# Reordering SyncE's issues at the change of images: store, skip-image load and half-image load

## The edit

In a period in which a chunk ends, SyncE now waits for the blend and issues the load of the new half image ahead of the edge columns, no longer at the period's end. The store of an image is issued in the period of its second chunk's blend, one period sooner. The skip image 2 is loaded in period 5 (before: 6) and the skip image 3 in period 7 of the closing step (before: period 0 of the opening step). All other engines' programs are unchanged.

```diff
@@ period(t, k, kind, r) of SyncE, after exchange(image, j, 0) @@
+                c = k - 3
+                ending = exists(kind, c) and ends(kind, c)
+                if ending:
+                    sp.wait_ge(blended, r * CHUNKS + (c % CHUNKS + 1))
+                    sp.sem_inc(stage_done, 1)
+                    if goes_on(kind, c):
+                        load_half(r + 1, c % CHUNKS)
                 c = k - 2
                 if exists(kind, c):
                     edge_columns(t, c)
...
                 if exists(kind, c):
                     edge_rows(t, c)
-                closing = kind in ("closing", "last")
-                if k == 6 and closing:
-                    load_stage(r, 2)
-                if k == 0 and kind in ("opening", "tail"):
-                    load_stage(r, 3)
+                c = k - 3
+                if ending and c % 2:
+                    store(r, c % CHUNKS // 2)
+                if k in (5, 7) and kind in ("closing", "last"):
+                    load_stage(r, k // 2)
                 if k in (6, 7) and kind in ("first", "opening"):
                     load_stage(0 if kind == "first" else r + 1, k - 6)
-                c = k - 3
-                if exists(kind, c) and ends(kind, c):
-                    sp.wait_ge(blended, r * CHUNKS + (c % CHUNKS + 1))
-                    sp.sem_inc(stage_done, 1)
-                    if goes_on(kind, c):
-                        load_half(r + 1, c % CHUNKS)
-                c = k - 4
-                if exists(kind, c) and ends(kind, c) and c % 2:
-                    store(r, c % CHUNKS // 2)
```

## The computation

```python
def step(u, _):
    ux, uy, uxx, uxy, uyy = _derivs(u)          # five clipped Sobel stencils
    g2 = ux * ux + uy * uy
    denK = jnp.maximum(1.0 + g2, EPS)
    K = jnp.clip((uxx * uyy - uxy * uxy) / (denK * denK + EPS), -5.0, 5.0)
    denH = jnp.sqrt(1.0 + g2 + EPS)
    H = ((1.0 + uy * uy) * uxx - 2.0 * ux * uy * uxy + (1.0 + ux * ux) * uyy) / (2.0 * denH ** 3 + EPS)
    H = jnp.clip(H, -5.0, 5.0)
    u = u + DT * jnp.clip(alpha * K + beta * H, -1.0, 1.0)
    return jnp.pad(u[:, :, 1:-1, 1:-1], ((0, 0), (0, 0), (1, 1), (1, 1)), mode='edge'), None
u, _ = jax.lax.scan(step, x, None, length=10)
x = 0.7 * u + 0.3 * x
x = conv2(relu(conv1(x))) + x                   # 3x3, 16 to 16 channels, with biases
```

## Baseline

| | |
|---|---|
| time, median of 3 runs | 37047.58 us (37030.91 to 37065.06) |
| the profiled execution: time, span | 37044.22 us, 37042.3 us |
| busy PE (TensorE), DVE (VectorE), ACT (ScalarE), POOL (GpSimd) | 33935.7, 32017.8, 32928.2, 21185.5 us |
| the last blend of the curvature flow starts at | 33350.7 us |
| `scale` on ScalarE (L463) | 256 times, median 1064 ns |
| `blend` on VectorE (L525, tame_stage) | 256 times, median 1220 ns |
| load of a skip image (L277) | 128 times, 1024 KB, median 6.7 us to landing |
| load of a half image (L271) | 256 times, 512 KB, median 5.1 us to landing |
| store of a blended image (L305) | 128 times, 1024 KB, median 10.1 us to landing |

### One profiled run, no edit

How to read it: one execution, slowest core, us unless ns; L and a number is a source line. 1 busy time by engine, 2 the same in 40 slices (tenths; PEclk the granted TensorE clock), 3 DMA queues, 4 the chain that set the end, 5 groups by cost and what they waited for, 6 DMA issues and landing times. The chain is left out here.

```text
span 37042.3 us, 454331 instructions
## 1 busy us (share of the span) xinstructions
PE 33935.7 (92%) x126400; PEld 23260.0 (63%) x126400; DVE 32017.8 (86%) x30550; ACT 32928.2 (89%) x33722; POOL 21185.5 (57%) x10245
## 2 busy tenths in 40 slices
PE   5999999999999999999999999999999999999999
PEld 3666666666666666666666666666666666666666
DVE  8999999999999999999999999999999999991111
ACT  5999999999999999999999999999999999993333
POOL 3666666666666666666666666666666666660000
PEclk9999999999999999999999999999999999999999
DMA  6555555555555555555555555555555555553333
GB/s 219 127 127 127 125 123 122 128 127 127 128 127 126 127 126 123 123 127 127 127 127 126 127 127 126 123 122 127 127 127 127 127 128 127 127 115 87 87 86 86
DMA packets 3056143, 4603.99 MB, mean 124 GB/s; under 512 B 2307140, under 2 KB 2307268, under 8 KB 2733380
## 3 DMA queue, kind: packets, MB, share of 16 engines
q1 hardware_dynamic: 2686276, 3247.70, 35.1%
q0 software_dynamic: 368640, 1342.34, 19.3%
HBM read 582.33 MB, written 268.44 MB: 23 GB/s over the span
## 5 line engine op out<-in xcount | busy, mean ns | idle before, releaser
L648 PE MATMUL tame_slot<-tame_split,tame_M 128*128 128x512 f32 x51200 | 15785.7, 430 | 2194.1 <-DVE tame_ux L525 1219.1
L648 PE MATMUL tame_slot<-tame_halo,tame_M 128*128 128x512 f32 x51200 | 14297.7, 401 | 0.0
L648 PEld LDWEIGHTS tame_slot<-tame_split,tame_M 128*128 128x128 f32 x51200 | 9328.8, 191 | 6940.6 <-issue 2217.8
L648 PEld LDWEIGHTS tame_slot<-tame_halo,tame_M 128*128 128x128 f32 x51200 | 9744.4, 190 | 2512.6
L375 POOL DMA_DIRECT2D tame_U<-tame_slope x2560 | 2242.8, 876 | 11277.0 <-DVE tame_slope L579 10936.8
L369 POOL TENSOR_TENSOR tame_ux<-tame_ux,tame_cross 128x1024 f32<-128x1024 f32 x2560 | 7239.1, 2828 | 434.0 <-POOL tame_ux L363 432.6
L363 POOL TENSOR_TENSOR tame_ux<-tame_ux,tame_uy 128x1024 f32<-128x1024 f32 x2560 | 6814.9, 2662 | 45.7 <-DVE tame_uy L525 45.7
L357 POOL TENSOR_TENSOR tame_split<-tame_U,tame_split 128x1024 fp32r<-128x1024 f32 x2560 | 6414.7, 2506 | 21.6 <-ACT tame_split L399 21.6
L658 PE MATMUL tame_slot<-tame_uxy,tame_unit 128*128 128x512 f32 x10240 | 5020.6, 613 | 775.8 <-ACT tame_uxy L428 714.7
L437 ACT ACTIVATE tame_slope<-tame_slope 128x2048 f32<-128x2048 f32 x2560 | 4910.3, 1918 | 234.8
L658 PEld LDWEIGHTS tame_slot<-tame_uxy,tame_unit 128*128 128x128 f32 x10240 | 1748.6, 190 | 3052.3 <-DVE tame_slot L548 1809.4
(11 more groups left out here) (75 smaller groups left out, 39521.6 us busy)
## 6 DMA issues: line engine op xcount, KB each, us to landing
tame_halo<-tame_split SPq DMA_DIRECT2D x2560, 520.0 KB
tame_U<-tame_slope POOLq DMA_DIRECT2D x2560, 512.0 KB, 6.0
tame_halo<-tame_split SPq DMA_DIRECT2D x2560, 260.0 KB
tame_halo<-tame_split SPq DMA_DIRECT2D x5120, 65.0 KB
tame_U<-in_x SPq DMA_DIRECT2D x256, 512.0 KB, 5.1
tame_stage<-in_x SPq DMA_DIRECT2D x128, 1024.0 KB, 6.7
mixed<-tame_stage SPq DMA_DIRECT2D x128, 1024.0 KB, 10.1
out<-res SPq DMA_DIRECT2D x672, 192.0 KB
```

The lines of the kernel that those rows point to most:

```text
L648: last = nc.tensor.matmul(ps[name][:, b * BANK:(b + 1) * BANK], M[0:lanes, matrix, :], rows(c, part)[:, b * y:(b + 1) * y, :], start=(n < ...
```

## Expected

The prediction took ScalarE to set the pace in the middle steps. Its terms summed as 37048 - 567 + 128 = 36609 us; it predicted 36600 us, range 36430 to 36850 us.

## On the chip

The kernel now needs 1.5% less time.

| | before | after |
|---|---|---|
| median | 37048.65 us (37030.91 to 37065.06) | 36507.72 us (36503.14 to 36509.90) |
| span of the profiled execution | 37042.3 us | 36501.2 us |

The kernel is 541 us faster, a ratio of 0.9854 (95% interval 0.9837 to 0.9871).

A forecast was written before the change was run, and what follows sets the result against it.

The forecast's parts named there:

- ScalarE's waits are paid almost in full: Middle steps: ScalarE, busy 686.05 of 700 us, sets the pace, so the kernel loses almost all its waiting time.
- The skip images one period sooner end all 370.2 us, the half images at the place of the columns nearly all of the 196.9: Change of images: skip loads some 13 us sooner end 370.2 us; half loads 10 us sooner end nearly all 196.9 us.
- Adding the two waits to 567 us: Change of images: ScalarE's waits for skip and half images, 370.2 and 196.9 us, together give 567 us.
- 128 us given back by VectorE waiting for the edge row: Even periods: edge columns behind 512 KB more in SyncE's queue; VectorE waits 1 us in four per round, 128 us.
- The strongest way to a slower kernel: 128 periods: edge columns held up 5 us or more, VectorE stalls 640 us, time about 37120 us; slower had chance 0.06.

## Review

### Why the prediction was right

The cause of the gain is ScalarE's waiting for loads that SyncE issued too late at the change of images. In the middle steps ScalarE is busy 686.05 of 700 us; at the change of images it stood 370.2 us for skip images and 196.9 us for half images. After the change 0.4 us of both are left, and the time fell by 541 us, from 37048.65 to 36507.72. That these loads are the cause is shown by moving them one at a time: each alone made the kernel faster, by 262 and by 128 us, and what was left of ScalarE's load waits was, but for 0.6 us, for the load that had not been moved. The stores moved together with the skip images, so their own share is not known.

- **ScalarE's waits are paid almost in full:** right. 566.7 us of its load waits ended, its wait for VectorE's slope grew by 22.7 us (60.0 to 82.7), which leaves 544.0 us, and the span of the profiled execution fell by 541.1 us. With only the skip images and stores sooner, 292 us of load waits ended, the wait for the slope grew by 34.4 us, and the span fell by 283 us (37042.3 to 36759.2; by the medians, against a time before taken beside them, 262 us).
- **The skip images one period sooner end all 370.2 us, the half images at the place of the columns nearly all of the 196.9:** right. Counted from the round's first scale, the half image went out after 43.4 us, where the forecast had it at 48.2 us, instead of 58.7. The skip image went out after 35.0 us instead of 58.0, so 23 us sooner and not the forecast's 13.
- **Adding the two waits to 567 us:** right for the whole change and only for it. ScalarE wants both loads one behind the other, in the scale and then in the split. Where the scale waited 6.05 us for its skip image, the half image issued behind that one had nearly landed, and the split waited 0.24 us. In turn a wait for a half image made ScalarE later at the next scale: with the half images in time, the same scale waited 7.65 us. So each wait hid a part of the other. With the skip images and stores sooner and the half image left at the period's end, the kernel took 36764.61 us, 262 us less than before, and the wait for half images grew to 274.3 us. With the half image alone sooner it took 36898.12 us, 128 us less, and the wait for skip images grew to 485.1 us. Alone the two win 390 us, together 541. The forecast took the rows as a sum of two causes; the sum holds only because both went.
- **128 us given back by VectorE waiting for the edge row, 1 us in four periods of each round, because the edge columns stand behind the half image:** the wait came, but its size and its cost were too large. It is 50.9 us (4.8 before), in 50 blends instead of 128, nearly all of them in two periods of a round and not four; 1.0 us each was right, the count was not. On ScalarE, which sets the pace, only 22.7 us more of waiting for VectorE's slope arrived, all that VectorE gained and lost taken together. The 105 us between that and the 128 are about as much as the forecast's sum of 36609 us lies above the measured 36507.72 (101 us). That the half image ahead of the columns holds them up is borne out for one of these two periods: with the half image back at the period's end, behind the row, the columns of the first round landed 2.9 us after their issue instead of 7.2, and over all rounds the waits of the third image's blends fell from 32.0 to 2.5 us, those of the fourth's only from 14.7 to 13.5. It was not all new, either: in the kernel before, the same columns also landed late, and the row was issued 8.7 us behind them (10.0 after), but there the blend stood for the scale anyway. The place ahead of the columns is still the better one of the two ahead of the row: with the half image put behind the columns, the row was waited for 138.5 us in 94 blends, ScalarE's wait for the slope was 212.2 us, and the kernel took 36647.36 us beside 37026.41 before (ratio 0.9897 against 0.9854). By which transfer the row came late there stays open.
- **A term that was missed:** the update's wait for GpSimd's accumulating DMA, 46.2 us before, fell to 1.7. In the runs it goes with the half image's place: 75.6 us with the half image at the period's end and the skip images sooner, 4.1 us with the half image alone sooner, 9.5 us with it behind the columns. Which transfer delays the accumulation was not tried, and what these 44.5 us are worth in time was not measured.
- **The strongest way to a slower kernel, the edge columns 5 us late and the blends stalled for 640 us:** did not happen; the longest wait of a blend for the row is 4.3 us, as it was before.

### What to carry to other kernels

When an engine that sets the pace waits for several loads one behind the other, a wait for one of them gives the next one time to land, and its row looks small. Bring all of them forward, or expect less than the row says: here rows of 370.2 and 196.9 us were worth 262 and 128 us alone, and 541 us together. Price a new wait on the engine that sets the pace: VectorE waited 46.1 us more for the edge row and 44.5 us less for an accumulating DMA, and on ScalarE 22.7 us of it arrived. In a queue that is issued in program order, a large load may go where the issuing engine would otherwise only be waiting for its next signal; issued a little later, still ahead of a small copy that another engine needs soon, it made this kernel slower than that (36647.36 us beside 36507.72).

### What was not expected of the hardware

Issuing the same four exchange DMAs took SyncE 9.72 us in the kernel before, from 1390.80, with a half image and a store issued at 1387.15 and 1387.96 just ahead. In the kernel after it took 2.69 us, from 1393.64, with one skip image issued at 1391.76 ahead. SyncE's issue time is thus no fixed price of a DMA. At the same place it took 8.27 us with the half image alone sooner, where a store was issued at 1389.73 just ahead, and 2.63 us with the skip images and stores sooner, where a half image and a skip image were issued at 1389.78 and 1390.50. With the half image behind the columns it took 5.92 us, behind two such loads again (1385.97 and 1387.97). A store just ahead goes with the longest issues; what sets the time is not shown.

TensorE's granted clock rose at the change of images, from 0.92 to 0.98 in the two windows of 96 activations. In the kernel before, a group of four matmuls took 2.08 us right after TensorE had stood idle for 5.12 us, and 1.12 us ahead of that; the granted clock was 1.00 of 2.4 GHz from 1410.00 to 1415.00 and 0.50 of it, the level of 1.2 GHz, from 1419.90 to 1423.70. Over the whole span TensorE was busy 33772.8 us instead of 33935.7. How much of the gain a faster restart of TensorE gave was not measured.
